# A second pair loaded and prepared by graph, PSUM banks assigned use by use, and a new order of work in a two-layer graph kernel

**Profile.** The page is one execution under the profiler, slowest core; times in us unless marked ns, Lnnn a source line. Parts: engine busy times, 40 slices in busy tenths (PEclk is TensorE's granted clock), DMA queues, the critical chain, the costliest instruction groups (busy, mean ns, idle before and its releaser), DMA issues.

```text
span 102.4 us, 1931 instructions; the slowest of 8 cores (100.0 to 102.4 us)
## 1 busy us (share of the span) xinstructions
PE 93.4 (91%) x530; PEld 78.1 (76%) x530; DVE 70.0 (68%) x271; ACT 62.1 (61%) x144; POOL 34.4 (34%) x65
## 2 busy tenths in 40 slices
PE   3994999999999999999999999999999989999840
PEld 3782989887889697898788989977778678887320
DVE  0702789769986884879782976468999673917790
ACT  5145377789969867695649777633953716366100
POOL 3123179758319304090012045005332700050400
PEclk9999999999999999999999999999999999999999
DMA  2469998860000000002000000000022002220014
GB/s 71 125 123 225 333 265 193 261 210 0 3 0 0 0 0 6 0 0 102 0 3 0 0 10 0 0 0 0 10 95 90 13 6 102 106 102 0 0 51 154
DMA packets 5666, 6.81 MB, mean 67 GB/s; under 512 B 789, under 2 KB 3862, under 8 KB 5656
## 3 DMA queue, kind: packets, MB, share of 16 engines
q1 hardware_dynamic: 5656, 6.69, 22.0%
HBM read 4.60 MB, written 2.10 MB: 65 GB/s over the span
## 4 chain that ended last, share of the span: by engine, by line
PE 74%; DMA 7%; DVE 7%; issue 3%; ACT 3%; SPq 2%; DVEq 1%; ACTq 0%
PE h_bank L920 8%; PE h_bank L923 7%; PE h_bank L921 7%; DMA adjts<-adjt_dram 7%; PE turn_bank L929 6%; PE part_bank L1057 5%; PE qkv_bank L994 5%; PE part_bank L1063 5%; PE part_bank L920 5%; PE qkv_bank L1001 4%; PE qkv_bank L995 4%; PE part_bank L923 4%; PE part_bank L921 4%; PE qkv_bank L1011 4%; PE h_bank L1084 2%
## 5 line engine op out<-in xcount | busy, mean ns | idle before, releaser
L472 ACT ACTIVATE h<-h_bank,rstd 128x512 f32<-128x512 f32 x16 | 11.0, 690 | 15.7 <-PE h_bank L923 15.5
L281 POOL TENSOR_TENSOR h<-h,const_all 128x512 f32<-128x512 f32 x8 | 10.3, 1291 | 21.4 <-ACT h L472 21.4
L920 PE MATMUL h_bank<-w_hi,h_hi 128*128 128x512 f32 x32 | 14.2, 443 | 0.3 <-DVE h_lo L706 0.3
L921 PE MATMUL h_bank<-w_lo,h_hi 128*128 128x512 f32 x32 | 12.6, 395 | 0.0
L929 PE MATMUL turn_bank<-ident,xn 128*128 128x128 f32 x64 | 10.4, 285 | 0.2 <-DVE xn L616 0.2
L994 PE MATMUL qkv_bank<-w_hi,h_hi 128*128 128x384 f32 x28 | 10.1, 359 | 0.2 <-ACT h_hi L406 0.2
L1063 PE MATMUL part_bank<-u,alpha 128*128 128x256 f32 x32 | 9.7, 401 | 0.6 <-DVE u L730 0.6
L737 DVE SCALAR_TENSOR_TENSOR hb<-part_bank,rinv,h 128x256 f32<-128x256 f32 x16 | 7.5, 478 | 3.8 <-PE part_bank L1063 3.6
L923 PE MATMUL h_bank<-w_hi,h_lo 128*128 128x512 f32 x32 | 10.0, 394 | 0.0
L1057 PE MATMUL part_bank<-p2s,alpha 128*128 128x257 f32 x32 | 9.8, 392 | 0.2 <-DVE hb L737 0.2
L995 PE MATMUL qkv_bank<-w_lo,h_hi 128*128 128x384 f32 x28 | 9.5, 338 | 0.0
(11 more groups left out here) (94 smaller groups left out, 215.2 us busy)
## 6 DMA issues: line engine op xcount, KB each, us to landing
xs<-x_dram SPq DMA_DIRECT2D x7, 256.0 KB, 7.5
out_dram<-xs SPq DMA_DIRECT2D x7, 256.0 KB, 2.0
adjts<-adjt_dram SPq DMA_DIRECT2D x8, 128.0 KB, 6.1
w_f<-w_wk_dram SPq DMA_DIRECT2D x3, 256.0 KB, 5.2
xs<-x_dram SPq DMA_DIRECT2D x2, 128.0 KB, 2.2
w_f<-wv_t_dram SPq DMA_DIRECT2D x1, 256.0 KB, 5.4
wvt_f<-w1v_t_dram SPq DMA_DIRECT2D x1, 256.0 KB, 7.0
out_dram<-xs SPq DMA_DIRECT2D x2, 128.0 KB, 1.8
```

Source lines behind the costliest of these rows:

```text
L281: pool.tensor_tensor(out=h01[:, p % R3, :, 0:D], in0=h01[:, p % R3, :, 0:D], in1=const_all[:, 0:D].unsqueeze(1).broadcast_to([P, G, D]), o ...
L472: act.activation(h01[:, p % R3, g], h01_bank[:, g], ACT.Copy, scale=rstd1[:, p, g:g + 1]).then_inc(h01_saved[g], 1)
L920: nc.tensor.matmul(out_, h_hi[:, c, g], w_hi_[:, c], start=c == 0, stop=False)
L921: nc.tensor.matmul(out_, h_hi[:, c, g], w_lo_[:, c], start=False, stop=False)
```

**Timings so far.**

| | before |
|---|---|
| time, median of 3 runs | 104.49 us |
| span of the profiled execution, slowest core | 102.4 us (cores 100.0 to 102.4) |
| TensorE busy | 93.4 us (91%), 530 multiplies |
| VectorE busy | 70.0 us (68%) |
| ScalarE busy | 62.1 us (61%) |
| GpSimd busy | 34.4 us (34%) |
| granted TensorE clock, mean of each core | 0.990 to 1.000 |

**Reference program.**

```python
h = relu(layernorm(x))
q, k = split(h @ W_qk.T); v = h @ W_v.T            # 64, 64 and 256 wide
w = softmax(sum((q @ k.T) / 8 * adj, axis=-1), over nodes)
x = x + w[:, None] * v

h = relu(layernorm(x))
Xw = h @ Wv + bv
e = leaky_relu(sj[None, :] + si[:, None] + ab)     # sj, si: Xw times the halves of aw
T = adj * exp(e);  T = T / (T.sum(-1) + 1e-12)
H = (h @ Wk[0] + bk[0]) + T @ h @ Wk[1] + bk[1] + T @ T @ h @ Wk[2] + bk[2]
x = x + relu(H)
```

**Patch.** It loads the first adjacency and the two graphs of pair 1's x ahead of the value weights. Pair 1 gets its norm, turn and split graph by graph, as pair 0 had (`norm_half`, `turn_half`, `split_half`). All eight PSUM banks become one array, and a table gives the bank of each use; TensorE's waits before a write are spelled out use by use in `bank_free`. The lists of all engines are new, so are the places and number of the warm-up multiplies, and some small buffers have one slot for each pair instead of three.

```diff
-    R2, R3 = 3, 3
+    R = 3
+    BY_GRAPH = 2
+    QKV_BANK = ((3, 2), (2, 1), (4, 6), (0, 3), (2, 6), (0, 3), (1, 5), (2, 0))
+    V_BANK = (0, 5)
+    HALF_BANK = ((1, 0), (4, 6))
+    TURN0_BANK = (None, None, 3, 0, 2, 4, 7, 0)
+    TURN1_BANK = (5, 2, 4, 5, 4, 5, 3, 1)
+    SCORE_BANK = (7, 1, 1, 4, 7, 3, 7, 6)
...
+    P2_BANK = ((7, 5), (2, 6), (4, 6), (3, 1), (4, 2), (2, 5), (2, 5), (0, 2))
+    H01_BANK = ((6, 7), (6, 3), (6, 2), (5, 4), (0, 6), (7, 7), (4, 0), (0, 2))
...
-        turn0_bank = ps("turn0_bank", [P, 512])
-        turn1_bank = ps("turn1_bank", [P, 512])
-        qkv_bank = ps("qkv_bank", [P, G, 512])
-        part_bank = ps("part_bank", [P, G, 512])
-        h01_bank = ps("h01_bank", [P, G, 512])
+        banks = ps("banks", [P, 8, 512])
...
-            load_first_x(0)
-            load_first_x(1)
-            load_w0()
+            load_x_half(0, 0)
+            load_x_half(0, 1)
+            load_wqk()
             load_adjt(0)
-            load_x(1)
+            load_x_half(1, 0)
+            load_x_half(1, 1)
+            load_wv()
             load_x(2)
             load_w2()
             load_fold()
...
-            first_norm(0)
-            first_norm(1)
-            split_w0()
-            scores(0)
-            statistics0(1)
+            norm_half(0, 1)
+            norm_half(0, 0)
+            norm_half(1, 0)
+            norm_half(1, 1)
+            scores(0)
+            split_w0()
+            statistics0(2)
...
+            split_half(1)
             softmax(0)
+            split_half(0)
...
-            def part_free(g, v=0, p2=0, u=0, hb=0):
-                if v:
-                    pe.wait_ge(qkv_saved[g], v)
...
+            def bank_free(first=None, scored=0, v=None, fold=0, const=0, h0=0, h1=0, x1=0, p2=None, si=0, h01=None,
+                          u=None, hb=None, half=None):
...
+            def turn_half(p, g, **free):
+                bank_free(**free)
+                pe.wait_ge(half_xn[g], p + 1)
+                turn(turned(HALF_BANK[p][g]), xn0[:, p], (g,)).then_inc(half_turned[g], 1)
...
-            warm_up(4)
-            first_turn(0)
-            warm_up(1)
-            first_turn(1)
-            first_qk(0)
-            first_qk(1)
-            warm_up(1)
-            first_v(0)
+            warm_up(4, 7)
+            turn_half(0, 1)
+            turn_half(0, 0)
+            first_qk(1)
+            first_qk(0)
+            turn_half(1, 0)
             adjacency_k(0, 1)
             adjacency_k(0, 0)
+            warm_up(2, 7)
             first_v(1)
-            scores_to_rows(0, first=1)
-            warm_up(8)
-            softmax_to_columns(0)
-            warm_up(4)
-            transpose_xn0(1, x1=1)
-            fold_logit_weights(first=1)
+            turn_half(1, 1)
+            scores_to_rows(0)
+            first_v(0)
             qkv_hi(1, 1)
             qkv_hi(1, 0)
-            transpose_xn1(0, fold=1)
-            qkv_lo(1, 1)
+            softmax_to_columns(0)
+            transpose_xn0(2)
             qkv_lo(1, 0)
+            qkv_lo(1, 1)
+            fold_logit_weights()
+            qkv_hi(2, 1)
...
-            first_weights(7, 1)
-            second_hop(6, 1, p2=8)
-            logits_to_rows(7, si=7)
-            second_hop(6, 0, p2=8)
-            first_weights(7, 0)
-            first_hop(6, 0)
-            second_hop(7, 1, u=7)
-            second_hop(7, 0, hb=7)
-            first_hop(6, 1, u=8)
-            first_hop(7, 0)
-            first_hop(7, 1, hb=7)
+            second_hop(7, 1)
+            second_hop(7, 0, h01=(0, 7))
+            first_hop(5, 0)
+            first_weights(7, 1)
+            first_hop(5, 1, u=(0, 7))
+            first_weights(7, 0, h01=(1, 7))
+            first_hop(6, 1)
+            first_hop(6, 0)
+            first_hop(7, 1)
+            first_hop(7, 0)
```

More of the change, by code:

```diff
@@ L111, in build @@
[L111 to L116, removed]
+        h0_hi, h0_lo = sb("h0_hi", [P, R, C, G, N], F32R), sb("h0_lo", [P, R, C, G, N], F32R)
+        qkvs = sb("qkvs", [P, R, G, QKV])
+        qak = sb("qak", [P, PAIRS, G, E])
+        wcol = sb("wcol", [P, PAIRS, G])
+        wbias, wexp = sb("wbias", [G, PAIRS]), sb("wexp", [G, PAIRS, N])
@@ new lines, in build, with turned, score_rows @@
+        leaky, edge_e = sb("leaky", [P, R, G, N]), sb("edge_e", [P, R, G, N])
+        alpha = sb("alpha", [P, R, G, N])
+        h01 = sb("h01", [P, R, G, 2 * D])
+        rsum1, rinv = sb("rsum1", [P, PAIRS, G]), sb("rinv", [P, PAIRS, G])
+        u = sb("u", [P, R, G, D])
+        hb = sb("hb", [P, R, G, D])
+        banks = ps("banks", [P, 8, 512])
+        AK = QKV
+        def turned(b):
+            return banks[:, b].rearrange("p (c g n) -> p c g n", c=C, g=G)
+        def score_rows(p):
+            return banks[0:G, SCORE_BANK[p], 0:N]
@@ L117, in build, with score_cols, logit_rows @@
+        def score_cols(p):
+            return banks[:, SCORE_BANK[p], N:N + G]
+        def logit_rows(p):
+            return banks[:, LOGIT_BANK[p], 0:G * N].rearrange("p (g n) -> p g n", g=G)
+        x_half = [sem_g(f"x_half{p}_") for p in range(BY_GRAPH)]
+        x_in = [None] * BY_GRAPH + [sem(f"x_in{p}") for p in range(BY_GRAPH, PAIRS)]
         adjt_in = [sem(f"adjt_in{p}") for p in range(PAIRS)]
@@ L225, in _ @@
             load_adjt(7)
-            for p in range(PAIRS - 1):
-                store_y(p)
+            store_y(0)
+            store_y(1)
+            store_y(2)
+            store_y(3)
+            store_y(4)
+            store_y(5)
+            store_y(6)
+            store_last_y(1)
             store_last_y(0)
-            store_last_y(1)
             sp.wait_ge(out_done, 16 * (PAIRS - 1 + G))
@@ L505, in _ @@
-            save_h01(0, 0)
-            split_h0(3)
-            edge_exp(0)
-            save_h01(0, 1)
             split_h0(4)
-            center1(1)
             save_qkv(3, 0)
             save_qkv(3, 1)
+            split_h0(5)
+            save_p2(0, 0)
+            save_p2(0, 1)
+            save_qkv(4, 1)
+            save_qkv(4, 0)
             center0(6)
             softmax_exp(2)
+            save_h01(0, 1)
+            center1(1)
+            softmax_exp(3)
+            split_h0(6)
@@ L515, in _ @@
+            save_qkv(5, 1)
+            save_qkv(5, 0)
+            leaky_logits(0)
+            split_h1(1)
             center0(7)
-            split_h1(1)
-            save_qkv(4, 0)
-            save_qkv(4, 1)
+            save_h01(0, 0)
+            center1(2)
             save_p2(1, 0)
-            softmax_exp(3)
+            softmax_exp(4)
+            split_h0(7)
+            edge_exp(0)
             save_p2(1, 1)
-            center1(2)
+            save_qkv(6, 1)
+            softmax_exp(5)
@@ L539, in _ @@
+            center1(3)
+            save_p2(2, 0)
+            save_p2(2, 1)
+            softmax_exp(6)
+            save_qkv(7, 0)
+            split_h1(3)
+            edge_exp(1)
+            save_h01(2, 0)
+            save_h01(1, 1)
             center1(4)
-            softmax_exp(5)
+            save_qkv(7, 1)
+            leaky_logits(2)
+            save_h01(3, 0)
+            edge_exp(2)
             save_p2(3, 0)
-            leaky_logits(2)
-            save_qkv(6, 0)
-            edge_exp(2)
@@ L559, in _ @@
-            save_h01(3, 0)
+            center1(6)
+            save_h01(3, 1)
+            save_h01(4, 0)
+            center1(7)
+            split_h1(6)
             save_p2(5, 1)
-            save_h01(4, 0)
-            softmax_exp(7)
-            center1(6)
+            save_p2(5, 0)
+            split_h1(7)
             leaky_logits(4)
-            save_p2(5, 0)
-            edge_exp(4)
             save_h01(4, 1)
             leaky_logits(5)
+            edge_exp(4)
+            save_p2(6, 1)
@@ L641, in split_h0 @@
             def split_h0(p):
-                dve.wait_ge(h0_hi_ready, p)
-                lo_, hi_ = (t[:, p % R2].rearrange("p c g n -> p (c g n)") for t in (h0_lo, h0_hi))
-                dve.tensor_tensor(out=lo_, in0=turn0_bank[:, :], in1=hi_.bitcast(F32),
+                dve.wait_ge(h0_hi_ready, p - BY_GRAPH + 1)
+                lo_, hi_ = (t[:, p % R].rearrange("p c g n -> p (c g n)") for t in (h0_lo, h0_hi))
+                dve.tensor_tensor(out=lo_, in0=banks[:, TURN0_BANK[p]], in1=hi_.bitcast(F32),
@@ L782, in _ @@
             statistics0(5)
+            scores(1)
+            moments0(5)
+            split_h1(0)
+            negate_mean0(5)
+            scores(2)
+            score_bias(1)
+            statistics0(6)
             softmax(1)
-            moments0(5)
-            negate_mean0(5)
+            moments0(6)
+            split_h0(4)
             make_x1(1)
-            statistics0(6)
             statistics1(1)
-            scores(2)
-            statistics0(7)
-            split_h0(3)
-            edge_weights(0)
@@ L793, in _ @@
-            moments0(6)
+            scores(3)
             moments1(1)
             negate_mean0(6)
```

(214 more changed lines are left out.)

693 lines of the change are left out of this document (277 added, 416 removed).

**Forecast.** From about 16 us on TensorE was taken to bound the kernel, so gains come from the ends: 104.5 - 2.3 (start) - 1.3 (end) = 100.9 us, 8 in 10 between 99.3 and 103.6.

**Outcome.** Change in run time: -3.4%.

The changed kernel takes 101.20 us (101.03 to 101.52, 4 runs) against 104.69 us (104.18 to 105.39) for the kernel before, a ratio of 0.966 (95% interval 0.961 to 0.971). It is 3.5 us faster. In a few executions the cores of one die show a lower granted clock and take longer; the ratios and intervals leave these out, the medians keep them.

A forecast was written before the change was run, and what follows sets the result against it.

The forecast's parts named there:

- A shorter time has to come from the two ends; the middle has almost nothing to give: Whole kernel: TensorE is busy 69.24 of 70.00 us between 25 and 95 us, so only start and end can shorten.
- The landing and splitting of the value weights: At the start: value weights land at about 10.9 us, splitting takes 2.0 us, so the product starts at about 12.9.
- The weights become the last condition, so pair 1's first product starts 3.5 us earlier: At the start: input prepared while TensorE idles, leaving the weights as last wait; product at about 12.9 instead of 16.41 us.
- The dropped warm-up multiplies bring nothing by themselves: At the start: the removed warm-ups lie in TensorE's idle time, so dropping them alone gains nothing.
- The preparation by graph: At the start: preparing the second pair's input per graph while TensorE is idle makes the 3.5 us earlier product possible.
- Work moved behind the start, 1.2 us: Behind the start: the logit weights' fold (0.95 us) and the softmax's small turn move there, costing about 1.2 us.
- the start's net: At the start: 3.5 us earlier less about 1.2 us of moved work, a net gain of 2.3 us.
- The end, 1.3 us net: After the last wide product: 4.2 us falls to an estimated 2.4, with 0.5 us of moved hops paid earlier.
- The slower side: In the middle: TensorE waits 4.2 us instead of 0.8, late weights cost 2.3 us; about 106 us, slower chance 0.08.

**Why the prediction was right in its sum and wrong in two of its terms.**

The main cause of the measured 3.5 us lies behind the start: TensorE's long middle stretch, from pair 1's first product to the last 512-column product, and the end behind it. On the slowest cores the middle takes 76.95 us instead of 77.98 though it holds 1.4 us more work, and the end, up to the last hop, takes 2.75 us instead of 4.18. Two parts of this were taken apart. Free PSUM banks, with the old lists of work, are worth 1.0 us of the kernel's time. The new place of the last pair's second hops, ahead of the last wide products, is worth 1.2 us by the ratios and 0.6 by the medians. The rest was not isolated. The new start adds only 0.5 us on the slowest core, though its load order is needed: with the old load order alone put back the kernel took 102.5 us instead of 101.2.

- **"A shorter time has to come from the two ends; the middle has almost nothing to give": wrong.** The forecast read 69.24 us busy of 70.00 as 0.8 us to win. The busy time holds waits, since the ends of multiplies are modelled. With the old lists of work and nothing but free banks and single-use small buffers, the same 445 multiplies had 75.80 us of busy time instead of 77.11, the stretch took 76.80 us instead of 77.98, and the kernel 103.7 us instead of 104.8 (ratio 0.990, 0.986 to 0.995). In the changed kernel the stretch has no idle time on the slowest core and takes 75.5 us at equal work, 1.3 us less still. On the two cores that start it three microseconds earlier it takes 78.1 and 78.2 us, 76.7 at equal work, as much as with free banks alone. So these 1.3 us go with the new lists only where the start is late; no run isolated them.
- **The landing and splitting of the value weights: right in sum.** Forecast were a landing at 10.9 and 2.0 us of splitting, done by 12.9; on the slowest core the split began at 9.96 and was done at 12.39 (11.6 to 13.2 over the cores). The landing was put about 1 us too late, the splitting 0.4 us too short.
- **"The weights become the last condition, so pair 1's first product starts 3.5 us earlier": the step that failed.** It began at 15.87 us instead of 16.41 on the slowest core. On none of the eight cores was it the weights that it waited for: they were split 0.5 to 3.5 us before. The multiplies ahead of it in TensorE's own list were the last condition, and from 10 us to 15.8 these ran at 1.2 GHz on the slowest core: four multiplies of pair 0's values took 1.91 us where another core took 1.03. The clock rose at 9.2 to 16.0 us, against 5.9 to 8.4 before. The two cores on which it rose at 9.2 started the product at 12.2 and 12.6 us, near the forecast 12.9, and were the shortest (96.8 and 97.3 us against 98.1 to 99.3).
- **"The dropped warm-up multiplies bring nothing by themselves": not borne out for the start.** With 7 warm-ups put into the gaps that TensorE has there, the clock rose at 4.7 to 7.8 us on seven cores and 10.8 on the last, the slowest core's product began at 13.96 us, and the kernel took 100.1 us instead of 101.2 (ratio 0.958 against 0.966; the intervals overlap, the spans of the cores agree with it). The dropped ones themselves were not put back at their old places, and most of those stood behind the rise of the clock. The Trainium skill, in "TensorE: Matmul & The Clock Gate", Part 1, puts it as "the default state is throttled, and activity releases the throttle". The traces agree in so far as the rise came early on seven cores where the gaps were filled; but with nearly equal gaps it came at 9.2 us on one core and at 14.8 on another, so the gaps alone do not account for it.
- **The preparation by graph**, which the forecast took as the means to the early start, is not: with pair 1 prepared as one pair, at the same early place, the kernel took 100.8 us (ratio 0.969 against 0.966).
- **Work moved behind the start, 1.2 us: about right**, 0.95 us measured. With it the start's net is not the forecast -2.3 us but +0.4 on the slowest core.
- **The end, 1.3 us net: right in mechanism, a little too large.** It is 1.43 us less behind the last wide product and 0.49 us of hops ahead of it, 0.9 us net. With the last pair's second hops put back behind the wide products, that part took 3.56 instead of 2.75 us, the part behind the last hop 4.11 instead of 3.74, and the kernel 101.8 us.
- **The slower side**, TensorE waiting 6% of the middle through bank hand-overs or late loads, did not come: the middle holds no idle time on the slowest core and 0.7 us on those that start early. Its own terms, 2.3 and 3.4 us on top of 100.9, add up to 106.6 us rather than about 106.

So it was luck that 100.9 us lay close to 101.2: two errors cancel on the slowest core, 2.7 us too much at the start and 2.4 us of the middle left out.

**What to carry to other kernels.**

An engine that is busy 99% of a stretch may still hold waits, so before the middle is called full, read the waits of its weight loads too. Here they listed 1.3 us of waits for the reader of a bank, in a stretch that showed 0.9 us idle, and free banks took 1.2 us off it. A gain at the start of a stretch can be lost again inside it: the two cores that began the middle early took 1.0 to 1.2 us longer over it.
- The same load order gave different arrivals on the cores of one execution: on the seven cores where the split of the value weights waited for their load, it began between 9.5 and 10.8 us in the changed kernel.
